# GpSimd's joins between its rstd operations, the crossbar transpose issued second, and a new order of loads, weight products and weight splits at the beginning

**Profiler page.** The page is one execution under the profiler, slowest core; times in us unless marked ns, Lnnn a source line. Parts: engine busy times, 40 slices in busy tenths (PEclk is TensorE's granted clock), DMA queues, the critical chain, the costliest instruction groups (busy, mean ns, idle before and its releaser), DMA issues.

```text
span 826.3 us, 15109 instructions
## 1 busy us (share of the span) xinstructions
PE 762.8 (92%) x5285; PEld 491.2 (59%) x5285; DVE 670.3 (81%) x1498; ACT 365.2 (44%) x606; POOL 250.5 (30%) x273
## 2 busy tenths in 40 slices
PE   6848899999999999999999999999999999999978
PEld 4444565656566565656656565665656566665645
DVE  5687888888888888888888888788888888787854
ACT  4352535444453634445363544436354444535230
POOL 2334323331433233142323324232332414223010
PEclk9959999999999999999999999999999999999989
DMA  9534383644528373552738354363835446353131
GB/s 328 135 61 105 65 192 77 140 99 93 150 59 188 76 172 81 94 149 60 169 76 190 77 115 113 68 161 76 190 76 116 112 82 157 65 115 77 39 68 48
DMA packets 157083, 93.28 MB, mean 113 GB/s; under 512 B 102208, under 2 KB 151680, under 8 KB 157056
## 3 DMA queue, kind: packets, MB, share of 16 engines
q1 hardware_dynamic: 157056, 92.93, 48.6%
HBM read 30.77 MB, written 12.58 MB: 52 GB/s over the span
## 4 chain that ended last, share of the span: by engine, by line
issue 33%; POOL 20%; PE 17%; DMA 14%; DVE 9%; SPq 5%; ACT 1%; POOLq 0%; DVEq 0%
PE bank L1041 13%; DMA hTp<-hn 12%; POOL rstd L451 7%; POOL hn L461 6%; POOL x L469 5%; DVE st L682 3%; PE bank L1110 3%; POOL hT L479 3%; SPq L384 3%; SPq L383 2%; DVE x L737 1%; DVE st L740 1%; DVE nmr L750 1%; DMA h_parts<-h2n 1%; DMA x<-in_w 1%
## 5 line engine op out<-in xcount | busy, mean ns | idle before, releaser
L451 POOL TENSOR_TENSOR rstd<-ve,minus_half 128x1 f32<-128x1 f32 (+1 forms) x80 | 66.9, 836 | 224.2 <-DVE ve L745 171.9
L559 ACT ACTIVATE h2n<-x,nmr,rstd 128x384 f16<-128x384 f32 x64 | 45.2, 707 | 180.6 <-DVE nmr L750 180.6
L461 POOL TENSOR_TENSOR hn<-h,hn 128x384 f16<-128x384 f32 x64 | 64.5, 1036 | 160.3 <-ACT hn L530 160.3
L479 POOL TENSOR_TENSOR hT<-hTp 128x512 f32<-128x512 f16 x48 | 54.5, 1162 | 157.3 <-DMA hTp<-hn 157.3
L1110 PE MATMUL bank<-WselfT_hi,h2Tp 128*128 128x384 f16 x384 | 102.0, 328 | 0.0
L1041 PE MATMUL bank<-hTp,G_hi 128*128 128x512 f16 x288 | 86.7, 383 | 3.9 <-DMA hTp<-hn 3.9
L750 DVE SCALAR_TENSOR_TENSOR nmr<-mv,rstd 128x1 f32<-128x1 f32 x64 | 57.4, 897 | 29.4 <-POOL rstd L451 29.4
L1041 PE MATMUL bank<-hT,tT 128*128 128x128 f32 x384 | 50.3, 291 | 21.6 <-ACT tT L540 21.5
L618 ACT ACTIVATE yz_hi<-bank 128x512 f16<-128x512 f32 x96 | 50.0, 593 | 43.1 <-PE bank L1041 42.9
L850 DVE SCALAR_TENSOR_TENSOR yz_lo<-bank,yz_hi 128x512 f16<-128x512 f32 x96 | 60.3, 684 | 9.2 <-ACT yz_hi L618 8.2
L842 DVE SCALAR_TENSOR_TENSOR yz_lo<-bank,yz_hi 128x512 f16<-128x512 f32 x96 | 58.9, 683 | 9.6 <-ACT yz_hi L602 9.6
(11 more groups left out here) (164 smaller groups left out, 1835.4 us busy)
## 6 DMA issues: line engine op xcount, KB each, us to landing
xin<-in_x SPq DMA_DIRECT2D x16, 768.0 KB, 5.2
h_parts<-hn SPq DMA_DIRECT2D x64, 192.0 KB, 3.8
h_parts<-h2n SPq DMA_DIRECT2D x128, 96.0 KB, 2.3
out<-x SPq DMA_DIRECT2D x64, 192.0 KB, 2.1
adj_l<-in_adj_lay SPq DMA_DIRECT2D x32, 256.0 KB, 5.0
adj_n<-in_adj_nat SPq DMA_DIRECT2D x16, 256.0 KB, 5.1
w1s<-in_w SPq DMA_DIRECT2D x3, 576.0 KB, 12.8
x<-in_w SPq DMA_DIRECT2D x3, 384.0 KB, 5.9
```

What stands on the lines that cost most here:

```text
L451: nc.gpsimd.tensor_tensor(rstd[:, ln, part], ve[:, ln, part], minus_half[:, part], ALU.pow).then_inc(signal, 1)
L461: nc.gpsimd.tensor_tensor(hn[:, i, 1], h[:, i], hn[:, i, 0], ALU.subtract).then_inc(g_h_lo, 1)
L479: nc.gpsimd.tensor_tensor(hT[:, c].rearrange("p (t w) -> p t w", t=TILES), hTp[:, :, 0, c], hTp[:, :, 1, c], ALU.add).then_inc(g_hT, 1)
L559: nc.scalar.activation(h2n[:, i, 0], x1[:, t.par, i], ACT.Relu, bias=nmr[:, 1, i:i + 1], scale=rstd[:, 1, i:i + 1]).then_inc(s_h2_hi, 1)
```

**Starting point.**

| | before |
|---|---|
| time, median of 3 runs (lowest, highest) | 829.73 us (827.54, 831.66) |
| the profiled execution: time, span | 828.09 us, 826.3 us |
| TensorE busy (matmul) | 762.8 us, 92% of the span |
| VectorE busy | 670.3 us, 81% |
| ScalarE busy | 365.2 us, 44% |
| GpSimd busy | 250.5 us, 30% |
| mean busy share of the 16 DMA engines, first slice to last | 0.9 in the first slice, 0.3 to 0.8 after it |
| 270 to 700 us: TensorE busy | 412.84 us of 430 us, granted clock 1.00 |
| 0 to 80 us: TensorE busy | 56.44 us of 80 us, granted clock 0.85 |

**Computes.**

```python
h = relu(ln(x))
q, k = h @ W1.T + b1, h @ W2.T + b2
att = q @ k.T / 28
dia = softmax(where(adj == 0, -1e9, att))
prior = softmax(where(adj == 0, -1e9, 6 * adj))
fusion = softmax(where(adj == 0, -1e9, dia * prior))
g1 = fusion @ h @ W3.T + b3
g2 = softmax(where(adj == 1, -1e9, att)) @ g1 @ W4.T + b4
x = x + g1 + g2
h = relu(ln(x))
ctx = adj @ (h @ Wadj.T + badj) / deg + adj.T @ (h @ Wrev.T + brev) / rdeg + h @ Wself.T + bself
# the relation terms are of rank two, since rels == adj: E[1] @ Wr.T and E[41] @ Wrr.T, times degrees
x = x + ctx + rel
```

**Patch.**

- In a turn GpSimd ran the three joins of turn t+1, then four times one rstd and one x + bias. Now each of the first three rstd is followed by one join, then comes the rstd of turn t+2, and then the four x + bias in a row.
- SyncE issues the crossbar transpose of hn after the first of the four placings, not after the last.
- In a turn ScalarE normalizes the rows of turn t+2 before its last three copies of aggregates, and casts them to their high part before the exponential of the scores.
- At the beginning the loads stand in another order (x first, W3 transposed last of the large ones), ten small matmuls run before the product G, the first product's maxima are spread before the product b1W2, W34 is formed after the scores, ScalarE computes the first masks and copies the biases, the bias rows are added by matmuls, and the rest of the weight splits (Wadj, Wrev, Wself, the rank rows) moves into turn 0.

```diff
+            load(Turn(0, 0))
             for c in range(C):
...
                 if c == 0:
-                    load(Turn(0, 0))
-            sp.dma_start(col[:], cols).then_inc(col_in, 16)
-            load_adj(Turn(0, 0))
+                    load_adj(Turn(0, 0))
+            sp.dma_start(b1c[:], cols).then_inc(col_in, 16)
             load_lay(Turn(0, 0))
-            for k in range(3):
-                sp.dma_start((W4T, W3n, W3s)[k], w34[k]).then_inc(w34_in[k], 16)
-            for to, v in ((bias0, b3), (b4bc, b4)):
-                sp.dma_start(to[:], v.rearrange("(a d) -> a d", a=1).broadcast_to([P, D])).then_inc(bias_in, 16)
+            for k in range(2):
+                sp.dma_start((W4T, W3n)[k], w34[k]).then_inc(w34_in[k], 16)
             load(Turn(0, 1))
...
                 sp.dma_start(w1s[:, k], w1[k]).then_inc(w1_in[k], 16)
-            sp.dma_start(WrTs[:], wr).then_inc(r_in, 16)
-            sp.dma_start(rows_b[:], rows_in).then_inc(r_in, 16)
+            for to, v in ((b3m, b3), (b34, b4)):
+                sp.dma_start(to[:], v).then_inc(b3_in, 16)
+            sp.dma_start(W3s, w34[2]).then_inc(w34_in[2], 16)
+            for to, v in ((WrTs, wr), (relL, rel), (rows_b, rows_in)):
+                sp.dma_start(to[:], v).then_inc(r_in, 16)
             load_adj(Turn(0, 1))
...
+            def place_half(parts, natural, tiles, signal, g, part):
+                sp.dma_start(parts[graph(g if part == 0 else 1 - g), tiles, g],
+                             natural[graph(g), tiles, part]).then_inc(signal, 16)
...
                 sp.wait_ge(g_h_lo, t.count(4, 4))
-                place(h_parts[:, t.par], hn, slice(0, TILES), h_placed[t.par])
-
-            def send_hT(t):
-                transpose(hTp, hn, slice(0, TILES), hT_in)
+                tiles, parts = slice(0, TILES), h_parts[:, t.par]
+                place_half(parts, hn, tiles, h_placed[t.par], 0, 0)
+                if not (isinstance(t.it, int) and t.index == 0):
+                    transpose(hTp, hn, tiles, hT_in)
+                for g, part in ((0, 1), (1, 0), (1, 1)):
+                    place_half(parts, hn, tiles, h_placed[t.par], g, part)
...
-            def join_hT(t):
+            def hT_arrived(t):
...
                 wait(pool, att_full, t.count(1, 0))
-                for c in range(C):
-                    nc.gpsimd.tensor_tensor(hT[:, c].rearrange("p (t w) -> p t w", t=TILES), hTp[:, :, 0, c], hTp[:, :, 1, c],
-                                            ALU.add).then_inc(g_hT, 1)
+            def join_hT(c):
+                nc.gpsimd.tensor_tensor(hT[:, c].rearrange("p (t w) -> p t w", t=TILES), hTp[:, :, 0, c], hTp[:, :, 1, c],
+                                        ALU.add).then_inc(g_hT, 1)
             def turn(t):
-                if not is_last(t, 1):
-                    join_hT(t.plus(1))
-                if not is_last(t, 1):
-                    x1_free(t.plus(1))
+                more, more2 = not is_last(t, 1), not is_last(t, 2)
                 for i in range(TILES):
                     rstd_of(t, (v_ve, t.count(4, i + 1)), g_rstd, 1, slice(i, i + 1))
-                    if not is_last(t, 1):
+                    if more and i < C:
+                        if i == 0:
+                            hT_arrived(t.plus(1))
+                        join_hT(i)
+                if more2:
+                    norm0(t.plus(2))
+                if more:
+                    x1_free(t.plus(1))
+                    for i in range(TILES):
                         add_bias(t.plus(1), i)
-                if not is_last(t, 2):
-                    norm0(t.plus(2))
-                if not is_last(t, 2):
+                if more2:
                     low_h(t.plus(2))
...
             norm0(Turn(0, 0))
+            rest_of_constants()
+            hT_arrived(Turn(0, 0))
+            for c in range(C):
+                join_hT(c)
             low_h(Turn(0, 0))
-            join_hT(Turn(0, 0))
             norm0(Turn(0, 1))
-            pool.wait_ge(v_bias, 2)
+            low_h(Turn(0, 1))
+            pool.wait_ge(s_bias, 1)
             x1_free(Turn(0, 0))
...
                 add_bias(Turn(0, 0), i)
-            low_h(Turn(0, 1))
             turns(pool, turn, turn)
...
+            def first_masks():
+                adj_i = adj_n[:, 0, :, 0]
+                act.wait_ge(nat_in[0], 16)
+                nc.scalar.activation(mask[:, 0:TILES], adj_i, ACT.Copy).then_inc(s_mask, 1)
+                nc.scalar.activation(mask[:, TILES:], adj_i, ACT.Identity, bias=1.0, scale=-1.0).then_inc(s_mask, 1)
+                nc.scalar.activation(neg[:, 0:TILES], adj_i, ACT.Identity, bias=minus_big[:], scale=BIG).then_inc(s_mask, 1)
+                nc.scalar.activation(neg[:, TILES:], adj_i, ACT.Copy, scale=-BIG).then_inc(s_mask, 1)
...
+                if isinstance(t.it, int) and t.index == 0:
+                    act.wait_ge(v_scale[2], 4)
+                    for k, name in enumerate(("WadjT", "WrevT", "WselfT")):
+                        high_weight(name, w1s[:, k], w1_in[k], 2 + k, s_W1_hi)
                 norm1(t, 0)
                 norm1(t, 1)
+                if isinstance(t.it, int) and t.index == 0:
+                    act.wait_ge(rows_full, 1)
+                    nc.scalar.activation(rows[:], rows_bank, ACT.Copy).then_inc(s_rows, 1)
                 norm1(t, 2)
...
                     copy_scores(n)
+                if more2:
+                    norm0(t.plus(2))
                 for k in range(C, 2 * C):
...
                 if more2:
-                    norm0(t.plus(2))
+                    high_h(t.plus(2))
                 if more:
                     exp_scores(n)
-                if more2:
-                    high_h(t.plus(2))
                 if more:
...
             first = Turn(0, 0)
+            act.wait_ge(consts_ready, 2)
+            nc.scalar.activation(table[:], minus_half[:, 0:1], ACT.Copy)
+            first_masks()
             norm0(first)
...
             act.wait_ge(v_tb, 1)
-            for c in range(C):
-                copy_tT(first, c)
+            copy_tT(first, 0)
             act.wait_ge(v_cols, 4)
             copy_drow(first)
+            copy_tT(first, 1)
+            copy_tT(first, 2)
+            norm0(Turn(0, 1))
             copy_scores(first)
+            high_h(Turn(0, 1))
+            exp_scores(first)
+            exp_fusion(first)
             act.wait_ge(v_scale[1], 6)
+            high_product("W34T", W34_bank, W34_full, 1, s_W34_hi)
             high_weight("W3T", W3s, w34_in[2], 1, s_W3_hi)
-            exp_scores(first)
-            high_product("W34T", W34_bank, W34_full, 1, s_W34_hi, (0,))
-            exp_fusion(first)
-            high_product("W34T", W34_bank, W34_full, 1, s_W34_hi, (1, 2))
-            norm0(Turn(0, 1))
             copy_fT(first)
-            high_h(Turn(0, 1))
+            act.wait_ge(bias_full, 1)
+            nc.scalar.activation(bias0[:], bias_bank, ACT.Copy).then_inc(s_bias, 1)
             copy_af(first)
-            act.wait_ge(v_scale[2], 4)
-            for k, name in enumerate(("WadjT", "WrevT", "WselfT")):
-                high_weight(name, w1s[:, k], w1_in[k], 2 + k, s_W1_hi)
             turns(act, turn, turn)
...
+            def down_scales():
+                dve.wait_ge(v_scale[2], 4)
+                nc.vector.tensor_scalar(down[:, 2:5], pow2[:, 2:5], 1.0 / H_SCALE, None, ALU.mult).then_inc(v_scale[2], 1)
+                nc.vector.tensor_scalar(hup[:], up[:, 4:5], H_SCALE, None, ALU.mult).then_inc(v_scale[2], 1)
+                dve.wait_ge(v_scale[2], 6)
+            def rank_rows():
+                dve.wait_ge(s_rows, 1)
+                nc.vector.tensor_scalar(rows[:], rows[:], row_scale[0:64], hup[0:64], ALU.mult, ALU.mult).then_inc(v_rows, 1)
+                dve.wait_ge(v_rows, 1)
+                dve.wait_ge(rank_zeros, 1)
+                nc.vector.tensor_copy(rank[0:64], rows[:]).then_inc(v_rank, 1)
+                dve.wait_ge(v_rank, 1)
+                nc.vector.tensor_tensor(rank[LO:64], rows[LO:64], rank[LO:64].bitcast(F32),
+                                        ALU.subtract).then_inc(v_rank, 1)
             def turn(t):
...
                     masks(n)
+                start = isinstance(t.it, int) and t.index == 0
+                if start:
+                    down_scales()
+                    mean_scales(t)
+                    low_weight("WadjT", w1s[:, 0], 2, (s_W1_hi, 1), v_W1_lo)
                 residual0(t, 0)
...
                     degrees(n)
+                if start:
+                    low_weight("WrevT", w1s[:, 1], 3, (s_W1_hi, 2), v_W1_lo)
                 residual0(t, 3)
...
                 split_h2(t, 3)
+                if start:
+                    rank_rows()
+                    low_weight("WselfT", w1s[:, 2], 4, (s_W1_hi, 3), v_W1_lo)
                 for k in range(C):
...
             first = Turn(0, 0)
-            dve.wait_ge(w12_in[0], 16)
```

(202 more changed lines are left out.)

84 lines of the change are left out of this document (31 added, 53 removed).

**Outcome.** The kernel now needs 1.6% less time.

The changed kernel takes 816.61 us (median of 4 runs, 815.59 to 817.93) against 829.14 us before (4 runs, 827.54 to 831.66): the ratio is 0.984, with a 95% interval of 0.982 to 0.987. It is 12.5 us faster. The profiled execution took 816.95 us, with a span of 815.2 us.

A forecast was written before the change was run, and what follows sets the result against it. The prediction took TensorE to bound the kernel, nearly always busy in the later turns. From 829.7 us it subtracted 7 us for the turns and net 12 us for the beginning, giving about 810 us, range 800 to 819 us.

The forecast's parts named there:

- VectorE's nmr is held up by GpSimd: In each turn, GpSimd's x + bias of 0.99 us, started just after the rstd, holds up VectorE's nmr, 0.897 us on the mean.
- The turns' 7 us: Over 14 turns, the fourth nmr saves about 0.75 us, three others may lose 0.17 us each; 3 to 11 us, likeliest 7.
- lower bound of 0.25 us a turn: In the turns, the gain called sure even if the three nmr beside joins lose 0.17 us each; 0.8 us if no worse.
- The beginning's 14 us: Before turn 0, TensorE's waits taken back: 8.5 us, some 3 us from earlier scores and 3 us from other waits.
- The first, 8.5 us: Between the scores and turn 0, TensorE's wait of 8.48 us before the transposes of Fn, with VectorE late, is taken back.
- The second term: In the beginning, the scores come earlier because W34 no longer stands in between; some 3 us.
- The third term: In the beginning, TensorE's other waits before turn 0 give 3 us.
- Splits in turn 0, 2 us back: In turn 0, weight splits moved there from the beginning give back about 2 us of its 14 us.
- Adding up the parts: Whole kernel: the turns' 7 us and the beginning's net 12 us are both subtracted from 829.7 us, giving about 810 us.
- The feared loss: Four x + bias in a row and earlier low parts delay VectorE; about 834 us; slower by over 0.5% given 0.04.

**Why the prediction was right in its range and wrong in its terms.**

The prediction said 810 us (800 to 819), as 829.7 minus 12 us for the beginning and 7 us for the turns. Measured were 816.6 us: faster, inside the range, 6.6 us above the value. The main cause of the 12.5 us is the shorter beginning: in the profiles 8.0 of the 11.1 us are won before turn 0, and with the new beginning alone, the turns as before, the kernel took 818.5 us. The later turns gave 5.1 us, and turn 0 and the last turn took 2.0 us back. This is no sum of two independent gains: the new order of the turns alone, with the old beginning, also gave most of the whole, 820.0 us. That the time still fell inside the range is owed to the width of the range: both gains were put too high, and their overlap was left out.

**VectorE's nmr is held up by GpSimd: right.** The step was that an nmr of one column takes 0.9 us because GpSimd's x + bias, started just behind the rstd, holds VectorE up. In the changed kernel the first three nmr of a turn have a join of 1.15 us beside them and the fourth has nothing. GpSimd and VectorE in one later turn of it:

```profile
406.53 1.15 POOL L489 TENSOR_TENSOR hT<-hTp 128x512 f32<-128x512 f16 x1
409.60 0.81 POOL L460 TENSOR_TENSOR rstd<-ve,minus_half 128x1 f32<-128x1 f32 x1 [1.92 <-DVE ve L779]
```

```profile
406.60 1.10 DVE L784 SCALAR_TENSOR_TENSOR nmr<-mv,rstd 128x1 f32<-128x1 f32 x1 [0.44 <-POOL rstd L460]
...
410.45 0.16 DVE L784 SCALAR_TENSOR_TENSOR nmr<-mv,rstd 128x1 f32<-128x1 f32 x1 [0.44 <-POOL rstd L460]
```

1.10 us beside a join, 0.16 us beside nothing, and before the change 0.95 us beside an x + bias of 1.00 us:

```profile
457.29 0.95 DVE L750 SCALAR_TENSOR_TENSOR nmr<-mv,rstd 128x1 f32<-128x1 f32 x1
```

```profile
457.23 1.00 POOL L469 TENSOR_TENSOR x<-xin,bias 128x384 f32<-128x384 f32 x1
```

The trace before could have settled this by itself, better than by an nmr of four columns: in its last turn, where no x + bias follows, the same operation of one column takes 0.16 us.

```profile
792.71 0.16 DVE L750 SCALAR_TENSOR_TENSOR nmr<-mv,rstd 128x1 f32<-128x1 f32 x1 [0.44 <-POOL rstd L451]
```

With the joins moved ahead of the first rstd all four took 0.16 us and the kernel took 788.4 us, 28 us less than the changed one. So the change took the x + bias away from the rstd, which was right, and put the joins in their place, which cost nearly all of it. The Trainium skill, page "SBUF — State Buffer", section "Who interferes with whom", says that a VectorE instruction with two SBUF inputs contends with a GpSimd instruction that reads SBUF and that the one that comes second blocks. By that rule nmr (inputs mv and rstd) is blocked for the length of the join, and these traces agree.

**The turns' 7 us: mis-sized, 5.1 us in turns 1 to 14, of which 1.8 us are the step's.** The step took the gain of the fourth nmr, less the loss of the first three, as TensorE's gain through the wait for tT. That wait did fall, from 20.1 to 11.5 us, but a second wait stands just ahead of it, for the placed parts of the first two tiles, and these stand behind two of the nmr that got 0.15 us longer: the part of the second tile was split off 15.6 us into the turn, not 15.3 us. This wait rose from 5.2 to 12.0 us, and the two together fell by 1.8 us. An ordinary pair of turns went from 94.95 to 94.69 us, 0.13 us a turn or 1.8 us in 14; the prediction's lower bound of 0.25 us a turn was the nearer one, and still too high. The rest of the 5.1 us is mostly two long turns of the profile before (49.33 and 49.14 us), in which the scores ran at half clock right behind those two waits:

```profile
515.06 4.57 PE L1041 MATMUL bank<-hT,tT 128*128 128x128 f32 x24 [1.41 <-ACT tT L540]
```

This row is of the kernel before; the same 24 products take 2.94 us elsewhere. Such turns come and go: the kernel with the new beginning alone had one of 49.30 us, the kernels with the new turns had 48.7 to 49.4 us in some.

**The beginning's 14 us: mis-sized, 6.3 us to TensorE's first product of turn 0 (56.32 to 50.06 us).** The prediction had three terms. The first, 8.5 us for the wait ahead of the transposes of Fn (the fusion weights), is where most of it went wrong: the wait was taken as going away whole, but it fell only from 8.48 to 4.79 us, and from the start of the scores to the transposes 3.2 us were won. One order in the new beginning holds those weights up: ScalarE's cast of h of turn 1 waits 3.2 us for a placing, and the exponential of the scores stands behind it. The second term, 3 us for earlier scores, gave 0.7 us: TensorE's products ahead of them ran at a mean granted clock of 0.83 between 16 and 26 us, and waited for tT for another 0.76 us. Even where the clock stayed at 1.00 there, in two later kernels with the same work up to that point, the scores started only 1.5 us earlier. The third term, 3 us from the other waits, gave 2.4 us, although two bias products of 2.96 us now stand between the transposes and the product of fusion and attention weights. With both orders turned round (the exponential ahead of the cast, those bias products behind that product) the wait was 2.52 us, turn 0 started 3.2 us earlier (1.8 to 3.2 us against all the kernels with the old orders) and the kernel took 814.6 us, about 2 us less and hardly clear of the noise. The 8.0 us are counted to ScalarE's first copy of turn 0; they are more than the 6.3 us because three weight casts of 1.24 us stood ahead of that copy before, and stand in turn 0 now.

**Splits in turn 0, 2 us back: mis-sized.** Against the kernel before turn 0 lost only 1.0 us, but that kernel's turn 0 had a loss of its own, which the change removes. With the new order of the turns and the old beginning turn 0 takes 49.3 us, with the whole change 54.6 us, 5.3 us more. Of this 3.3 us are TensorE's wait for VectorE, and 2.3 us are products of its own, six for the rows of rank two, which moved into turn 0 with the splits. The wait for tT is 1.2 us longer and the one for placed parts 1.7 us shorter. Behind the wait for VectorE TensorE is at half clock for about 3.4 us (1.00 up to the wait, a mean of 0.79 over 80 to 88 us), which makes no part of the difference, as the other kernel is at half clock for about as long at the start of its turn 0. The Trainium skill, page "TensorE: Matmul & The Clock Gate", section "Part 1: The HAM clock gate", says that a gate sets TensorE's clock by how busy it has been lately; the granted clock here agrees.

**Adding up the parts: the step that failed.** The prediction added the two parts as if they were independent. Alone they give 10.7 and 12.2 us, together 12.5 us, so 10.4 us of the sum are not there; the profiles, one each, give 9.7 and 9.5 us alone and 11.1 us together, an overlap of 8.1 us. Of this 5.8 us lie in turn 0. One part is shown: the 4.3 us that the turns' part wins there, the wait of 2.55 us for the transposed h and the half clock behind it, are removed by the new beginning as well. Another is that the splits and what goes with them lengthen turn 0 by 5.3 us in the whole change and by 3.8 us with the new beginning alone: there TensorE waits 1.4 us, not 3.3 us, for VectorE, whose split of Wself takes 1.42 us and not 2.04 us. The rest, about 2 us, lies in the later turns, where long turns come and go; it stays open and is of the size of the runs' scatter.

**The feared loss: not there.** The four x + bias in a row do hold VectorE up where it shifts the scores (one of its operations takes 1.24 us on the mean now, not 0.69 us), but TensorE never waits for those in the later turns, and VectorE wins the same time back on the masks (their cast went from 0.82 to 0.28 us), as no join runs beside them any more.

**What to carry to other kernels.**

Before taking an operation of GpSimd as free because GpSimd is idle, look at what VectorE does beside it: here a VectorE operation of one column, 0.16 us alone, took about as long as the GpSimd operation of 1.0 or 1.15 us that started just before it. Behind each hand-over from GpSimd to VectorE in a chain that ends TensorE's waits, leave GpSimd empty; putting the long work at another place of the turn was worth 28 us here, where swapping one long operation for another was worth about 2 us. Look in the trace for the same operation in a turn where its neighbour is missing, such as the last one. A wait that goes away often uncovers the next one: before taking it back whole, look for what else is late by then. When two parts of a change remove waits in the same stretch, run each alone before adding them up, and count a wait of TensorE together with the half clock behind it.

**What the runs showed of the hardware that was not expected.**

- The mean of an nmr hides two values: 0.16 us alone, and the rest of GpSimd's operation otherwise (0.95 us beside 0.99 us, 1.10 us beside 1.15 us).
- Not only operations with two inputs were held up: before, the cast of the masks, with one, took 1.25 us in a turn where a join of 1.15 us had started 0.06 us ahead of it (at 448.94 us), and 0.28 us in the changed kernel's later turns, with no join beside it.
- A crossbar transpose of hn takes its queue for 5.3 us behind all four placings and 4.3 us behind one, and neither order of the queue changed the time of the full change (816.1 and 816.6 us).
- Two waits of 0.61 and 1.41 us with 1.3 us of work between them were followed in some turns, not in others, by the scores at half clock: 4.57 us for what takes 2.94 us.
